# Four transformer-like layers, dense expert stages: gate rows spread over the partitions by DMA instead of by matmul

### What does this kernel compute?

```python
xf = x.reshape(-1, D)                       # (2048, 64)
gate_logits = xf @ Wg + bg                  # (2048, 8)
top_w, top_i = jax.lax.top_k(gate_logits, 2)
top_w = jax.nn.softmax(top_w, axis=-1)
w_dense = jnp.sum(jax.nn.one_hot(top_i, E) * top_w[..., None], axis=1)
out = jnp.zeros_like(xf)
for e in range(E):
    h = jax.nn.gelu(xf @ W1[e] + b1[e], approximate=False)      # 64 -> 256
    out = out + w_dense[:, e:e + 1] * (h @ W2[e] + b2[e])       # 256 -> 64
```

### Which lines change?

The gates are no longer split and no longer spread by TensorE. VectorE copies the 16 gate rows out of PSUM into WTS (now 16 partitions, float32), one DMA stores them to a table in memory (gate_scratch, 64 KB) at the start of each dense stage, and for each expert one DMA reads its two rows of the table and writes each to the 64 partitions of its half (512 KB), into one of two buffers in turn: the former GB buffers and XC, which is free during the expert stage. The buffer of expert e is loaded again for expert e+2 once the second block of expert e is combined. VectorE multiplies straight by that buffer. The gate matmuls, the copies of banks 6 and 7 and the selector casts on GpSimd are gone; GpSimd prepares weights in layer 1 only. Counts of semaphores change with that, and the store semaphores of several scratch tensors become one (scratch_stored; the parts of the diff that only rename it are cut).

```diff
--- before.py
+++ after.py
@@ -170,7 +170,6 @@
         Z = sb("Z", [P, COLS])
         CST = sb("CST", [P, C_END])
         SEL = sb("SEL", [P, E * P])
-        SELE = [sb(f"SELE{s}", [P, P], F32R) for s in range(2)]
         NEGHALF = sb("NEGHALF", [P, GT])
         VAR = sb("VAR", [P, GT])
         VEPS = sb("VEPS", [P, GT])
@@ -184,7 +183,7 @@
         RL = sb("RL", [P, 6, GT * E])
         RS = sb("RS", [P, 10, GT])
         GATE = sb("GATE", [P, GT * E])
-        WTS = sb("WTS", [P, COLS], F32R)
+        WTS = sb("WTS", [2 * E, COLS])
         ROUTER = sb("ROUTER", [P, 4 * HALVES * E])
         RBIAS = sb("RBIAS", [P, 3 * E])
         B1 = sb("B1", [P, 3 * E * HCH])
@@ -201,7 +200,7 @@
         GEL = [t[:, u * BLK:(u + 1) * BLK] for t, n in ((GELT, 4), (SQ, 2), (RB, 2)) for u in range(n)]
         HWTT = sb("HWTT", [P, 4 * BLK])
         YG = [HWTT[:, b * BLK:(b + 1) * BLK] for b in range(NB)]
-        GB = [HWTT[:, (2 + b) * BLK:(3 + b) * BLK] for b in range(NB)]
+        GR = [HWTT[:, 2 * BLK:4 * BLK], XC]
         FREE = NB
         HFREE = 3
         HWT = [HWTT[:, u * BLK:(u + 1) * BLK] for u in range(4)]
...
@@ -457,16 +457,26 @@
                         sp.wait_ge(S["h_ready"], 64 * m - 8 * (1 - e))
                     load_w1(m, e, e)
                     if m:
-                        sp.wait_ge(S["gy_ready"], 4 * (m * E + e - 1))
+                        sp.wait_ge(S["gy_ready"], 2 * (m * E + e - 1))
                     load_w2(m, e, e)
+            def load_gate(e, slot):
+                sp.dma_start(GR[slot][:], g_d[:, bass.ds(e, 1), :].to_broadcast([HALVES, C, COLS])).then_inc(S[f"g_loaded{slot}"], 16)
+
             def rest_experts(m):
+                sp.wait_ge(S["wts_ready"], 2 * m + 2)
+                sp.dma_start(g_d.rearrange("h e x -> (h e) x"), WTS[:]).then_inc(S["scratch_stored"], 16)
+                sp.wait_ge(S["scratch_stored"], (32, 48, 96)[m])
+                load_gate(0, 0)
+                load_gate(1, 1)
                 with sp.Fori(0, E // 2 - 1) as i:
                     for e in range(2):
                         sp.wait_ge(S["h_ready"], i * 16 + (64 * m + 8 * (e + 1)))
                         load_w1(m, i * 2 + e + 2, e)
-                        sp.wait_ge(S["gy_ready"], i * 8 + 4 * (m * E + e + 1))
+                        sp.wait_ge(S["gy_ready"], i * 4 + 2 * (m * E + e + 1))
                         load_w2(m, i * 2 + e + 2, e)
+                        sp.wait_ge(S["y_used"], i * 4 + (16 * m + 2 * e + 2 + FREE))
+                        load_gate(i * 2 + e + 2, e)
             first_experts(0)
...
@@ -575,7 +585,7 @@
             ch = Chain(pool, S["pool_step"])
             pool.memset(NEGHALF[:], -0.5).then_inc(S["setup_done"], 1)
             pool.memset(VPADT, 0.0).then_inc(S["setup_done"], 1)
-            pool.memset(WTS[:].bitcast(F32), 0.0).then_inc(S["setup_done"], 1)
+            pool.memset(WTS[:], 0.0).then_inc(S["setup_done"], 1)
             pool.memset(KVQ[:], 0.0).then_inc(S["setup_done"], 1)
             for hf in range(HALVES):
                 pool.memset(ZP[hf][:].bitcast(F32), 0.0).then_inc(S["setup_done"], 1)
@@ -592,27 +602,17 @@
                     ch.link(pool.tensor_tensor(LNT[:, 1, :], LNT[:, 0, :], NEGHALF[:], ALU.pow))
                     pool.tensor_tensor(LNT[:, 2, :], LNT[:, 0, :], LNT[:, 1, :], ALU.mult).then_inc(S["dev2_ready"], 1)
-            def prepare_experts(m):
-
-                steps = 1 if m == 1 else 0
-
-                def pair(i, first):
+            def prepare_experts():
+                def pair(i):
                     for e in range(2):
-                        if not (m == 0 and first):
-                            pool.wait_ge(S["gy_ready"], i * 8 + (4 * (m * E + e - 1) - 1))
-                        pool.wait_ge(S[f"w1_loaded{e}"], i * 16 + 16 * (m * E // 2 + 1))
+                        pool.wait_ge(S[f"w1_loaded{e}"], i * 16 + 16 * (E // 2 + 1))
                         pool.sem_inc(S["pool_gate"], 1)
-                        if m == 1:
-                            pool.tensor_scalar(EG[e][:], EW[e][:, 0:HID], EW[e][:, HID:HID + 1], None, ALU.mult).then_inc(
-                                S["pool_step"], 1)
-                            pool.wait_ge(S["pool_step"], i * 2 * steps + (ch.n + e * steps + 1))
-                            pool.sem_inc(S["pool_gate"], 1)
-                        pool.tensor_copy(SELE[e][:], SEL[:, bass.ds(i * 2 * P + e * P, P)]).then_inc(S["w1_ready"], 1)
-
-                pair(0, True)
+                        pool.tensor_scalar(EG[e][:], EW[e][:, 0:HID], EW[e][:, HID:HID + 1], None, ALU.mult).then_inc(
+                            S["w1_ready"], 1)
+
+                pair(0)
                 with pool.Fori(1, E // 2) as i:
-                    pair(i, False)
-                ch.n += E * steps
+                    pair(i)
             layernorm(0)
@@ -634,10 +634,9 @@
                 pool.tensor_tensor(accv, accv, POOL_SMP[at % 2][:], ALU.add).then_inc(S["psmp_used"], 1)
                 pool.wait_ge(S["psmp_used"], at)
             layernorm(1)
-            prepare_experts(0)
             layernorm(2)
             layernorm(3)
-            prepare_experts(1)
+            prepare_experts()
             pool.wait_ge(S["x_ready"], 2)
             pool.memset(KA.rearrange("p a x -> p (a x)"), 0.0).then_inc(S["kv_clear"], 1)
             pool.memset(VPAD.rearrange("p n x -> p (n x)"), 0.0).then_inc(S["kv_clear"], 1)
@@ -658,7 +657,6 @@
                 pool.tensor_tensor(OACC, OACC, POOL_RING[at % RING], ALU.add).then_inc(S["pvprod_used"], 1)
                 pool.wait_ge(S["pvprod_used"], at)
             layernorm(5)
-            prepare_experts(2)
             pool.wait_ge(S["x_ready"], 10)
             ch.link(pool.memset(H2, 0.0))
...
@@ -911,9 +909,6 @@
                     if j % 4 == 3:
                         mm.then_inc(S["wt_ready"], 1)
-            def gate_rows(slot, b):
-                nc.tensor.matmul(PS[6 + b][:], SELE[slot][:], blk(WTS, b), start=True, stop=True).then_inc(S["gy_ready"], 1)
-
             def experts(m):
                 def hidden(slot, b, chunk):
                     w1 = EG[slot] if m == 1 else EW[slot]
@@ -936,7 +931,10 @@
                         for b in range(NB):
                             end = last and e == 1 and b == 1
                             if b == 1 and not end:
-                                pe.wait_ge(S["w1_ready"], i * 2 + (8 * m + e + 2))
+                                if m == 1:
+                                    pe.wait_ge(S["w1_ready"], i * 2 + (e + 2))
+                                else:
+                                    pe.wait_ge(S[f"w1_loaded{1 - e}"], i * 16 + 16 * (m * E // 2 + 1 + e))
                             for chunk in range(HCH):
                                 pe.wait_ge(S["gelu_done"], i * 16 + (64 * m + 8 * e + 4 * b + 2 * chunk + 2))
                                 if not end:
@@ -944,13 +942,14 @@
                             if b == 0:
                                 pe.wait_ge(S[f"w2_loaded{e}"], i * 16 + 16 * (m * E // 2 + 1))
                             pe.wait_ge(S["y_used"], i * 4 + (16 * m + 2 * e + b + 1))
-                            pe.wait_ge(S["wts_ready"], 2 * m + b + 1)
-                            gate_rows(e, b)
                             project(e, b)
                 pe.wait_ge(S["z_ready"], 2 * (2 * m + 1) + 2)
-                pe.wait_ge(S["w1_ready"], 8 * m + 1)
+                if m == 1:
+                    pe.wait_ge(S["w1_ready"], 1)
+                else:
+                    pe.wait_ge(S["w1_loaded0"], 16 * (m * E // 2 + 1))
                 hidden(0, 0, 0)
                 hidden(0, 0, 1)
                 idle_turns(2, 7)
@@ -1349,30 +1348,26 @@
             def split_gates(m):
                 for b in range(NB):
                     dve.wait_ge(S["wt_ready"], 2 * m + b + 1)
-                    hi = blk(WTS[0:16], b)
-                    ch.link(dve.tensor_copy(hi, PS[6 + b][0:16, :]))
-                    dve.tensor_tensor(blk(WTS[32:48], b), PS[6 + b][0:16, :], hi.bitcast(F32), ALU.subtract).then_inc(S["wts_ready"], 1)
-
-            def combine(b, steps, count, bias):
-
-                dve.wait_ge(S["gy_ready"], steps - 1)
-                y = YG
+                    dve.tensor_copy(blk(WTS, b), PS[6 + b][0:2 * E, :]).then_inc(S["wts_ready"], 1)
+
+            def combine(slot, b, count, bias):
+                dve.wait_ge(S["gy_ready"], count)
                 dve.sem_inc(S["dve_gate"], 1)
-                dve.tensor_copy(GB[b], PS[6 + b][:]).then_inc(S["gb_ready"], 1)
-                dve.wait_ge(S["gb_ready"], count)
-                dve.wait_ge(S["gy_ready"], steps)
-                dve.sem_inc(S["dve_gate"], 1)
-                dve.scalar_tensor_tensor(y[b], PS[4 + b][:], bias, GB[b], ALU.add, ALU.mult).then_inc(S["y_used"], 1)
```

(42 more changed lines are left out.)

### Where does the old version spend its time?

How to read it: one execution, slowest core, us unless ns; L and a number is a source line. 1 busy time by engine, 2 the same in 40 slices (tenths; PEclk the granted TensorE clock), 3 DMA queues, 4 the chain that set the end, 5 groups by cost and what they waited for, 6 DMA issues and landing times.

```text
span 822.4 us, 12085 instructions
## 1 busy us (share of the span) xinstructions
PE 709.7 (86%) x4195; PEld 396.3 (48%) x4195; DVE 478.3 (58%) x766; ACT 291.8 (35%) x524; POOL 290.3 (35%) x230
## 2 busy tenths in 40 slices
PE   5993679898999889997558999899956978999996
PEld 4562658754333343333323444433231445888884
DVE  2300899943555565544998994654674764444452
ACT  1111920001665235653653000356535032444440
POOL 5000166641000141122993992100110503666651
PEclk9997798999999999999998999999987979999999
DMA  8155320011000001000300001001100036777743
GB/s 212 49 118 94 133 98 1 1 27 26 18 27 21 14 0 27 22 26 3 110 28 2 1 0 51 8 19 29 33 0 1 0 106 218 245 238 236 237 138 83
DMA packets 41179, 55.48 MB, mean 67 GB/s; under 512 B 11248, under 2 KB 32368, under 8 KB 40912
## 3 DMA queue, kind: packets, MB, share of 16 engines
q1 hardware_dynamic: 35464, 50.19, 20.9%
q0 software_dynamic: 2496, 3.84, 1.4%
q10 hardware_dynamic: 3168, 0.79, 0.4%
HBM read 46.21 MB, written 13.31 MB: 72 GB/s over the span
## 4 chain that ended last, share of the span: by engine, by line
PE 58%; DVE 23%; DMA 6%; issue 4%; POOL 4%; ACT 4%; SPq 1%; DVEq 0%; POOLq 0%; ACTq 0%
PE ps L921 11%; PE ps L927 10%; PE ps L1148 7%; DVE ARENA L1553 5%; PE ps L979 5%; PE ps L1170 4%; PE ps L1061 3%; DVE ARENA L1585 3%; PE ps L863 3%; PE ps L915 2%; DVE ARENA L1449 2%; POOL RSTD L588 2%; PE ps L1137 2%; PE ps L1103 1%; DMA LN<-in_ln 1%
## 5 line engine op out<-in xcount | busy, mean ns | idle before, releaser
L701 ACT ACTIVATE SQ<-ps 128x512 f32<-128x512 f32 x16 | 9.6, 597 | 209.6 <-PE ps L874 209.6
L863 PE MATMUL ps<-CST 128*128 128x512 f32 x160 | 78.8, 642 | 0.0
L715 ACT ACTIVATE GELT<-ps,B 128x512 f32<-128x512 f32 x96 | 58.2, 688 | 34.1 <-PE ps L921 34.0
L1365 DVE SCALAR_TENSOR_TENSOR HWTT<-ps,B,HWTT 128x512 f32<-128x512 f32 x48 | 36.0, 750 | 56.2 <-PE ps L927 55.5
L588 POOL TENSOR_TENSOR RSTD<-VEPS,NEGHALF 128x8 f32<-128x8 f32 x16 | 27.1, 1708 | 110.3 <-DVE VEPS L1224 101.8
L921 PE MATMUL ps<-Z,EW 64*128 64x512 f32 x256 | 64.5, 622 | 0.0
L1148 PE MATMUL ps<-ARENA 64*128 64x128 f32 x468 | 62.4, 280 | 1.7 <-DMA ARENA<-w_rows 1.0
L1661 DVE TENSOR_TENSOR ARENA<-ARENA,ps 128x512 f32<-128x512 f32 x39 | 26.8, 687 | 60.1 <-ACT ARENA L845 58.3
L1148 PEld LDWEIGHTS ps<-ARENA 64*128 64x128 f32 x468 | 55.0, 187 | 4.6 <-ACT ARENA L828 2.0
L658 POOL TENSOR_TENSOR ARENA<-ARENA 128x1024 f32<-128x1024 f32 x21 | 50.5, 2406 | 18.0 <-DVE ARENA L1585 16.8
L1585 DVE TENSOR_TENSOR ARENA<-ARENA,ps 128x1024 f32<-128x1024 f32 x48 | 54.4, 1210 | 3.8 <-ACT ps L780 3.8
(11 more groups left out here) (251 smaller groups left out, 1430.1 us busy)
## 6 DMA issues: line engine op xcount, KB each, us to landing
ARENA<-w_rows SPq DMA_DIRECT2D x39, 576.0 KB
EW<-in_experts SPq DMA_DIRECT2D x24, 128.5 KB, 2.1
w_rows<-in_swiglu SPq DMA_DIRECT2D x2, 1536.0 KB
z_rows<-ARENA SPq DMA_DIRECT2D x4, 512.0 KB, 4.5
ARENA<-v_scratch SPq DMA_DIRECT2D x32, 55.0 KB
conv_scratch<-ARENA SPq DMA_DIRECT2D x2, 864.0 KB
ARENA<-conv_scratch SPq DMA_DIRECT2D x8, 216.0 KB, 5.8
EW<-in_experts SPq DMA_DIRECT2D x24, 64.0 KB, 1.8
```

The source lines that it names most:

```text
L715: act.activation(GEL[u % 8], PS[u % 4][:], ACT.Gelu, bias=B1[:, bass.ds(i * 8 + (m * 16 + (u // 8) * 2 + chunk), 1)]).then_inc(S["gelu_don ...
L863: nc.tensor.matmul(PS[bank][:], IDENT, CST[:, 0:BLK], start=True, stop=True, skip_group_check=True)
```

### What were the times without the change?

| | |
|---|---|
| median of 3 runs | 827.54 us (826.87 to 828.63) |
| the profiled execution's own time | 824.18 us |
| its span | 822.4 us |
| busy in the span: TensorE, VectorE, ScalarE, GpSimd | 86%, 58%, 35%, 35% |
| mean granted TensorE clock | 0.954 |
| first and last gate matmul in the trace (48 in all) | 211.3 us, 592.2 us |
| TensorE busy from 222 to 270 us (layer 0's experts) | 48.00 us of 48.00, clock 1.00 |
| DMA in the same stretch | 22 GB/s, 8% busy |

### Did it help?

New time over old: 1.0991, so slower.

The kernel with the change takes 910.83 us (median of 4 runs, 905.22 to 912.18) against 828.01 us before (4 runs): a ratio of 1.0991, 95% interval 1.095 to 1.1033. It is slower by 83 us where 19 us less was forecast.

The account below looks back on a forecast made before the run. The prediction took TensorE to bound the dense expert stages, with the gate loads hidden. From 827.5 us it took 20.6 us of gate matmuls and added 1.5 us for stage starts: 808.4 us, range 804.5 to 813.

Parts of the forecast that it names:

- TensorE sets the pace: Dense expert stages: TensorE limits each 512-column block, 4.22 us before and 3.79 us after, above ScalarE's 2.75 us.
- 0.43 us per block go with the gate matmul: Dense expert stages: removing the gate matmul from 48 blocks takes 20.6 us off the path.
- the sum: Whole kernel: 827.5 us minus 20.6 us of gate matmuls plus 1.5 us lost at stage starts gives 808.4 us.
- the gate loads hide behind 7.6 us of work: Steady state of the dense stages: 512 KB gate loads, priced at 4.5 us, fit within an expert's 7.6 us.
- the start of a stage is tight: Dense stage start: first gates need 8 to 10 us against 9.5 us of TensorE work; 0.5 us lost per stage.
- the kernel gets slower if an expert waits for its gates: Gate loads: 64 partitions reading one row load slowly; 10 us an expert adds 37 us, 865 us; slower had chance 0.04.

### Why was the prediction wrong?

**The main cause.** The kernel got slower, 910.83 us against 828.01, because the DMA load that spreads an expert's gates takes longer than TensorE's work on that expert. This load runs on two of the 16 DMA engines, because its source pattern has an outermost extent of two (the halves). It moves 52 GB/s at a busy share of 0.13, and 512 KB take 10.1 us. With one load for each half, whose pattern has 64 outside, the same bytes of the same rows came at 208 GB/s and the kernel took 805.99 us in place of 910.83; with the shape kept and different source rows for the partitions it stayed at 909.56 us; with four outside the rate was 103 GB/s and the time 829.23 us. The Trainium skill, "DMA: Bandwidth & Descriptors", section "Why a DMA increments its semaphore by 16 and not by 1", states the rule: the number of engines is the largest one up to 16 that divides the slowest extent above 1 of both patterns. The traces agree as far as they go: 2 outside gave a share of 0.13 (2/16 is 0.125), 4 gave 0.27 (4/16 is 0.25), and 64 and 128 gave 0.78 and 0.69 over the first microseconds of loading, with single microseconds above 0.95. No run here has an extent such as 3 or 20, on which a largest divisor and a plain upper bound of 16 would differ, nor a small extent in the destination.

**TensorE sets the pace, and 0.43 us per block go with the gate matmul: the second is right, the first only where the load is spread.** As changed, TensorE was busy for 67.4 of the 92.1 us of a stage and did not set the pace. With one load for each half, a block is 1.92 us of hidden layer and 1.87 us of projection with nothing between, and the second dense stage fell from 66.5 to 60.2 us. The kernel came out at 0.9757 of the one before (0.9691 to 0.9823), which on 827.5 us is 807.4 us (802 to 813); the forecast was 808.4 us. So near a hit has a little luck in it: the gain of a stage was 6.3 us where 16 x 0.43 us are 6.9, and the 0.5 us that the sum put down for a gap at the start, which did not come, made up the difference. Apart from that, what the sum had wrong was the price of the load.

**That transfers of 512 KB and 256 KB took 4.5 and 4.0 us, so that the gate loads hide behind 7.6 us of work: the step that failed.** The price was taken from transfers of the same bytes or half of them (512 KB stores of token rows, 256 KB loads of a scratch tensor) without looking at the access pattern. At 52 GB/s the 512 KB stores could not have landed in 4.5 us; the new load has that rate. On the two engines that it uses it is 10.1 us of transfer, and the expert's weights (192.5 KB over 16 engines, 12 KB for each, about 0.5 us at 26 GB/s) are added to those same two. So by this estimate an expert takes about 10.6 us, not 7.6. The trace has 10.6 to 10.8 us from one expert's hidden layer to the next, each time released by weights that had stood behind a gate load (start us, length us, instruction, and in brackets how long TensorE had stood still and for what):

```profile
255.65 1.99 PE L916 MATMUL ps<-Z,EW 64*128 64x512 f32 x8 [2.94 <-DMA EW<-in_experts]
266.42 2.58 PE L916 MATMUL ps<-Z,EW 64*128 64x512 f32 x8 [2.71 <-DMA EW<-in_experts]
277.20 1.99 PE L916 MATMUL ps<-Z,EW 64*128 64x512 f32 x8 [1.49 <-DMA EW<-in_experts]
```

In the third stage the first gate load was issued 3.9 us after the gate transposes began, the eighth had landed 88.0 us later, which is 11.0 us for each, and the last projection ended 0.9 us after that: these are the 92.7 us of the stage. The two engines never rest in a stage (in the first, the share of each microsecond from 213 to 298 us is 0.12 or more), and they are the bottleneck.

**That the start of a stage is tight and 0.5 us is lost there: harmless where the load is spread, far too little as changed.** With one load for each half the first combine started 7.9 us after the gate transposes ended (216.9 against 208.97 us), within the 9.5 us of work that TensorE has; no gap followed. As changed, the first combine came at 224.2 us, 16 us after the transposes, and TensorE stood still twice:

```profile
225.03 3.68 PE L922 MATMUL ps<-GELT,EW 128*64 128x512 f32 x8 [7.50 <-DVE HWTT L1356]
234.28 3.79 PE L916 MATMUL ps<-Z,EW 64*128 64x512 f32 x8 [5.56 <-DMA EW<-in_experts]
```

That is 13.1 us at the start of the first stage, and 14.6 and 13.4 us in the two later ones, where the sum had 0.5.

**That the kernel gets slower if an expert waits for its gates, 865 us at 10 us an expert: the right mechanism, with a wrong reason, and 4 chances in 100 for any slowdown.** The reason given was that many partitions read one row. One row read by all 128 partitions in one transfer came at 215 GB/s and the kernel took 807.77 us, so a repeated source row costs nothing that shows. The 10 us per expert were near the 11.0 measured, but the loss was priced at 37 us and came to 83: 24 x (11.0 - 8.44) is 61 us by the same working, and the start of each stage came on top.

**What made the loss harder to see.** The chain of waits names the expert weights, not the gates, as its largest item (16% of the span), since the small loads queue behind the gate load on the two slow engines: 128.5 KB landed 14.4 us after issue instead of 2.1 us. The Trainium skill, "DMA: Bandwidth & Descriptors", section "Queues, rings and completion order", says that each DMA engine consumes its queue's descriptors in ring order; the landings here agree. What to mend was the transfer in front, not the one that is waited for: with one load for each half, the weights land in 3.7 us.

### What carries over to other kernels?

Price a new transfer by its bytes and its access pattern: look at the outermost extent (in these runs that of the source decided) before taking the time of another transfer of the same size. Where it is a small number such as a count of halves, issue one transfer for each, so that the partitions stand outside. In these traces a GB/s row that kept coming back to one low rate, at a busy share of 2/16 or 4/16, was a transfer on two or four engines, and the wait that it caused was booked on what was queued behind it.

### What did the runs show that I had not expected?

- A repeated source row costs nothing that shows: 215 GB/s with one 4 KB row read by 128 partitions, and 52 against 53 GB/s for repeated and different rows in the slow shape.
- One engine moves 26 GB/s of such rows whether two of them work (52 GB/s) or four (103 GB/s).
- The waits cost clock too. TensorE stood still from 217.5 to 225.0 us; the granted clock was 0.95 from 219 to 220 us and 0.50 from 220 us on, the level of 1.2 GHz. It stayed there through 3.7 us of work and a second standstill from 228.7 to 234.3 us, and a hidden layer that takes 1.92 us at 2.4 GHz took 3.79 us; with TensorE at work without a gap from 234.3 us, the clock was back at 1.00 from 241 us. Over the two later stages its mean was 0.85 against 1.00 before.
- That lower clock did not set the time of the changed kernel. In the second stage, the kernel with the same load shape and different source rows had a mean clock of 0.91 and the changed kernel one of 0.85, and both took 92.1 us: the two DMA engines set the pace, not TensorE.
